# Two 16-head attention stages: order of the vector engine's side work, row sums inside the stage, and value products between the two half slots

## What was changed

In layer 0, VectorE reads its misc results ahead of the maxima of a slot instead of after them, the K projection moves from slot 5 to slot 4, and GpSimd's splitting of Q and K into parts starts at slots 3 and 5 instead of 4 and 7. In both layers the value products of a slot are issued after its first half (one bank of each kind) instead of after its second. In layer 4 all misc slots move by one. In both, the row sums (`bn_stats`) of a finished tile of X are taken in the four slots behind Y, and the small stage ahead of layers 1 and 5 no longer takes them.

```diff
-        SPLIT_AT = (4, 7)
+        SPLIT_AT = (3, 5)
...
         if causal:
-            at = {"HT": 0, "Q": 2, "MAX": (9, 14, 18, 3), "K": 5, "HEADS": (11, 15, 19, 6), "OT": 8, "Y": 13, "V": 17}
+            at = {"HT": 0, "Q": 2, "MAX": (9, 14, 18, 3), "K": 4, "HEADS": (11, 15, 19, 6), "OT": 8, "Y": 13, "V": 17}
         else:
-            at = {"HT": 0, "Q": 4, "QS": 6, "K": 8, "KS": 10, "MAX": (12, 20, 28, 2), "HEADS": (18, 24, 30, 14),
-                  "OT": 16, "Y": 22, "V": 26}
+            at = {"HT": 1, "Q": 5, "QS": 7, "K": 9, "KS": 11, "MAX": (13, 21, 29, 3), "HEADS": (19, 25, 31, 15),
+                  "OT": 17, "Y": 23, "V": 27}
...
-                    for j in range(QUADS):
-                        for v in range(NV):
-                            slot = PER_QUAD * j + PVS[v][3]
-                            if slot == u and b.exp:
-                                pv(b, 0, j, v)
-                            if slot == u + SLOTS and b.finish:
-                                pv(b, -1, j, v)
+                        if n == 0:
+                            for j in range(QUADS):
+                                for v in range(NV):
+                                    slot = PER_QUAD * j + PVS[v][3]
+                                    if slot == u and b.exp:
+                                        pv(b, 0, j, v)
+                                    if slot == u + SLOTS and b.finish:
+                                        pv(b, -1, j, v)
...
+            def sums_of_rows(b, t):
+
+                tile = b.at(TPS, t - TPS)
+                dve.wait_ge(misc_free, misc_index(b, ("Y",)) + 1)
+                nc.vector.bn_stats(halves[:, tile, :], X[:, tile, :])
+
             def body(dve, b):
                 for u in range(SLOTS):
+                    turned = [(what, misc_base(b) + n) for n, (slot, what) in enumerate(misc_uses(b))
+                              if slot == u and what[0] in ("HEADS", "Y")]
+                    if causal:
+                        for what, index in turned:
+                            misc_keep(b, what, index)
                     if b.maxes:
                         maxima(b, u)
...
+                    if not causal:
+                        for what, index in turned:
+                            misc_keep(b, what, index)
+                    if b.finish and 0 < u - at["Y"] <= TPS:
+                        sums_of_rows(b, u - at["Y"] - 1)
...
-            layernorm_stats(nc, f"l{n}", X, halves, stats, summed=n in (0, 2, 3, 4))
+            layernorm_stats(nc, f"l{n}", X, halves, stats, summed=n < 6)
```

More of the change, by code:

```diff
@@ L187, with attention16 @@
               ((0, 2, 0), (1, 2, 2 * P)))
-def attention16(nc, tag, io, X, stats, identity, causal, rope, biased):
+def attention16(nc, tag, io, X, halves, stats, identity, causal, rope, biased):
     with Stage(nc, tag) as s:
@@ L739, in maxima, with misc_keep @@
                     last.then_inc(max_done, 1)
+            def misc_keep(b, what, index):
+                dve.wait_ge(misc_full, index + 1)
+                if what[0] == "HEADS":
+                    normalise(b, what[1])
+                else:
+                    x = X[:, b.tiles(-1), :].rearrange("p t c -> p (t c)")
+                    if biased:
+                        dve.wait_ge(biased_x, b.at(1, 0))
+                    nc.vector.tensor_tensor(x, x, misc[:, :], ALU.add).then_inc(misc_free, 1)
+            def sums_of_rows(b, t):
+                tile = b.at(TPS, t - TPS)
+                dve.wait_ge(misc_free, misc_index(b, ("Y",)) + 1)
+                nc.vector.bn_stats(halves[:, tile, :], X[:, tile, :])
             def body(dve, b):
                 for u in range(SLOTS):
+                    turned = [(what, misc_base(b) + n) for n, (slot, what) in enumerate(misc_uses(b))
[3 more added lines that the diff above has]
+                            misc_keep(b, what, index)
                     if b.maxes:
                         maxima(b, u)
[L745 to L755, removed]
+                    if not causal:
[3 more added lines that the diff above has]
+                        sums_of_rows(b, u - at["Y"] - 1)
                     if u == SLOTS // 2 and b.project_next:
@@ L3079, in build @@
         for n in layers:
-            layernorm_stats(nc, f"l{n}", X, halves, stats, summed=n in (0, 2, 3, 4))
+            layernorm_stats(nc, f"l{n}", X, halves, stats, summed=n < 6)
             if n in (0, 4):
                 sub = {k[3:]: v for k, v in io.items() if k.startswith(f"a{n}_")}
-                attention16(nc, f"l{n}", sub, X, stats, identity, causal=(n == 0), rope=(n == 4), biased=(n == 0))
+                attention16(nc, f"l{n}", sub, X, halves, stats, identity, causal=(n == 0), rope=(n == 4), biased=(n == 0))
             elif n in (1, 3):
```

## The computation

```python
x = x + attn_a0(layernorm(x))   # layer 0: 16 heads of 8, causal, biases
x = x + ffn(layernorm(x))       # layer 1: mixture of experts
x = x + attn_b0(layernorm(x))   # layer 2: window attention
x = x + ffn(layernorm(x))       # layer 3
x = x + attn_a1(layernorm(x))   # layer 4: 16 heads of 8, rope, no mask
x = x + mix(layernorm(x))       # layer 5: channel mix
x = x + delta(layernorm(x))     # layer 6: gated delta rule
x = x + mix(layernorm(x))       # layer 7

def attn(x):                    # one of the two
    q, k, v = x @ w_q, x @ w_k, x @ w_v            # (B, T, 16, 8) each
    s = einsum('bhqd,bhkd->bhqk', q, k) / sqrt(8)  # layer 0: masked above the diagonal
    return (softmax(s) @ v).reshape(B, T, C) @ w_out
```

## Baseline

| | before |
|---|---|
| median of 3 runs | 4722.77 us (4721.4 to 4724.99) |
| profiled execution, its own time | 4724.2 us |
| its span | 4722.4 us |
| PE busy (matmul) | 3682.5 us, 78% |
| DVE busy (VectorE) | 3120.5 us, 66% |
| ACT busy (ScalarE) | 2317.5 us, 49% |
| POOL busy (GpSimd) | 1914.5 us, 41% |
| mean granted TensorE clock | 0.884 |

### Its profile

One profiled execution on the slowest core, in us unless ns is written; L12 is line 12 of the kernel. 1 busy time (PEld: TensorE's weight loads), 2 busy tenths in 40 slices (PEclk: granted clock), 3 DMA queues, 4 the chain that ended last, 5 costly groups with the idle time before them and its releaser, 6 DMA issues. The chain is left out here.

```text
span 4722.4 us, 166652 instructions
## 1 busy us (share of the span) xinstructions
PE 3682.5 (78%) x69308; PEld 2254.8 (48%) x69310; DVE 3120.5 (66%) x7343; ACT 2317.5 (49%) x5046; POOL 1914.5 (41%) x2850
## 2 busy tenths in 40 slices
PE   4888884384999999982757999999668799875555
PEld 2444443381555555552741333333346688862224
DVE  5778764354666666643466888888576456537877
ACT  1767671252555555530533777778545333225443
POOL 2555541664555555524643232231112243304441
PEclk9999995696999999985876999999878799987777
DMA  2112216120000000021221111111002211030001
GB/s 78 62 62 66 62 39 89 56 77 27 2 2 2 2 2 2 2 17 52 61 74 50 49 48 51 48 48 36 3 27 81 76 45 45 18 83 18 27 18 38
DMA packets 254930, 194.42 MB, mean 41 GB/s; under 512 B 81794, under 2 KB 223043, under 8 KB 254531
## 3 DMA queue, kind: packets, MB, share of 16 engines
q1 hardware_dynamic: 245826, 171.19, 13.6%
q0 software_dynamic: 8704, 17.91, 1.1%
HBM read 115.21 MB, written 73.28 MB: 40 GB/s over the span
## 5 line engine op out<-in xcount | busy, mean ns | idle before, releaser
L738 DVE TENSOR_REDUCE l_M<-l_max_bank 128x1 f32<-128x512 f32 (+2 forms) x1792 | 977.5, 607 | 272.3 <-PE l_max_bank L521 140.9
L690 ACT ACTIVATE l_probs<-l_exp_bank 128x512 f32<-128x512 f32 x1664 | 898.6, 598 | 266.9 <-PE l_exp_bank L550 256.0
L521 PE MATMUL l_max_bank<-l_KS,l_QS 48*128 48x512 bf16 (+3 forms) x2048 | 547.0, 357 | 85.9 <-DMA l_KS<-l_parts_dram 59.3
L504 PE MATMUL l_out_bank<-l_probs,l_V 128*32 128x256 f32 (+2 forms) x6656 | 535.8, 394 | 37.2 <-ACT l_heads_out L641 36.2
L550 PE MATMUL l_exp_bank<-l_QS,l_KS 49*128 49x512 bf16 (+3 forms) x2048 | 539.0, 345 | 0.3
L521 PEld LDWEIGHTS l_max_bank<-l_KS,l_QS 48*128 48x128 bf16 x2048 | 143.3, 95 | 404.5 <-DVE l_M L738 173.6
L420 POOL TENSOR_SCALAR_AFFINE_SELECT l_probs<-l_probs 128x256 f32<-128x256 f32 x512 | 198.7, 406 | 307.6 <-ACT l_probs L690 303.5
L1890 DVE TENSOR_REDUCE l_M<-l_max_bank 128x4 f32<-128x512 f32 x256 | 175.6, 686 | 135.9 <-PE l_max_bank L1704 135.9
L504 PEld LDWEIGHTS l_out_bank<-l_probs,l_V 128*32 128x32 f32 x6656 | 134.6, 108 | 253.8 <-ACT l_probs L690 125.6
L459 POOL TENSOR_TENSOR l_qk<-l_qk,l_cos 128x512 f32<-128x512 f32 x32 | 40.7, 1271 | 514.7 <-ACT l_rot L659 514.6
L1550 POOL TENSOR_TENSOR l_rms<-l_rms,l_minus_half 128x20 f32<-128x20 f32 x64 | 227.2, 3550 | 5.4
(11 more groups left out here) (424 smaller groups left out, 10420.5 us busy)
## 6 DMA issues: line engine op xcount, KB each, us to landing
l_parts_dram<-l_parts SPq DMA_DIRECT2D x64, 384.0 KB, 2.5
l_QS<-l_parts_dram SPq DMA_DIRECT2D x128, 96.0 KB
l_KS<-l_parts_dram SPq DMA_DIRECT2D x128, 96.0 KB
l_kqv_dram<-l_in_out SPq DMA_DIRECT2D x16, 768.0 KB, 3.6
l_core_ring<-l_kqv_dram SPq DMA_DIRECT2D x48, 256.0 KB, 3.5
l_rows<-main_sorted_in SPq DMA_DIRECT2D x152, 64.5 KB, 1.8
l_QS<-l_parts_dram SPq DMA_DIRECT2D x128, 64.0 KB
l_KS<-l_parts_dram SPq DMA_DIRECT2D x128, 64.0 KB
```

The source lines that it names most:

```text
L504: last = nc.tensor.matmul(out_bank[STRIP * h:STRIP * (h + 1), q0:q1], V[:, par, kb, 4 * j + h, :], probs[:, n, h % 2, col + q0:col + q1], ...
L521: return nc.tensor.matmul(max_bank[:, max_head(b, u, g) % MAX_RING, col:col + W[t]], QS[64 * g:64 * g + ROWS, to, i, t * P:(t + 1) * P], K ...
L690: nc.scalar.activation(probs[:, n, EXP_ORDER[h], :], exp_bank[:, e % EXP_RING, :], ACT.Exp, scale=float(D) ** -0.5).then_inc(exp_done, 1)
L738: last = nc.vector.reduce_max(heads[:, :, parity, t], scores_of[:, :, col:col + W[t]], AX.X)
```

## Measured

Run time went up by 0.97%.

| | before | after |
|---|---|---|
| median | 4723.53 us (4721.4 to 4724.99, 4 runs) | 4767.25 us (4760.52 to 4777.3, 4 runs) |
| ratio, 95% interval | | 1.0097 (1.0081 to 1.0112) |
| span of the profiled execution | 4722.4 us | 4758.8 us |

The account below looks back on a forecast made before the run. Layers 0 and 4 were taken to be paced by TensorE, VectorE and ScalarE taking turns at rings of three banks, none full. The sum was 4723 - 28 + 8 - 11 - 10 = 4682 us, between 4650 and 4714 us.

Parts of the forecast that it names:

- Products in the middle feed the reductions more evenly: Layer 4: value products between a slot's two maxima banks take back a tenth of VectorE's 104 us of starving, -10 us.
- The way to a slower kernel that was named: Layers 0 and 4: waits for copied heads and GpSimd's masks grow, about 32 + 64 us, ending at 4775 us; held unlikely.
- Row sums: Small stages ahead of layers 1 and 5 lose about 14 us each, -28 us; layer 4's attention gives back +8 us.
- Order in layer 0: Layer 0: VectorE's addition to X ahead of two reductions frees the misc bank about 1.1 us sooner a sequence, -11 us.

## Looking back

### Why the prediction was wrong

The main cause is the place of the value products, in the middle of a slot instead of at its end. With them back at the end in both attentions, and the slot table of layer 4 that served the middle position put back too, the rest of the change makes the kernel 1% faster (4668.8 us) instead of 1% slower (4767.3 us). In the changed kernel the row sums left the two small stages, -25.6 us; layer 0 ended 1.2 us later, a gain of 37.6 us from its new order and a loss of 38.8 us from the middle position; and layer 4 took 60.5 us longer. In one of layer 4's periods TensorE was busy for 48.95 us instead of 47.21 us with the same products, and idle for 4.2 us instead of 2.7 us.

- **"Products in the middle feed the reductions more evenly: -10 us."** This step failed, in sign. Moved alone in layer 4, the products made the kernel 1.4% slower (4786.3 us) and the stage 70 us longer. In the changed kernel VectorE starved for 43.7 us in 300 us instead of 39.1 us. The argument counted when VectorE gets banks and not what TensorE pays. In the middle they leave the score products before and after a slot boundary as one run of four only where no misc product (a projection, a transpose or the output product) stands at the boundary; 16 times a sequence one does, and splits them in two pairs, at 0.64 us instead of 0.54 us. With the misc products moved to the middle as well, beside the value products, TensorE's busy time went back to 47.23 us, the regular period fell from 53.1 to 51.3 us and the kernel to 4730.9 us, 36 us of the stage.
- **What was overlooked: the misc slots of layer 4, all one later.** The prediction gave the shift no price. It brings GpSimd's work on K over VectorE's normalisation of a coming sequence, which stayed at slot 16: 1.7 us became 2.2 us in the changed kernel, 2.5 us with the misc products in the middle, and 2.95 us with the value products of layer 4 alone back at the end. TensorE's wait right behind it was 0.83 us before, and 1.22, 1.92 and 2.58 us in these three. With the normalisation two slots later, on top of the misc products in the middle, the stage fell from 916.7 to 889.9 us, 2.5 us below that of before. These two parts, 36 and 27 us, cover the 60 us that layer 4 had lost. The second was measured on top of the first; in the changed kernel itself the normalisation was not moved alone.
- **The way to a slower kernel that was named, at 4775 us: the waits for the copied heads and for the masks.** The measured time lies near it, but by chance; by its own terms it comes to 4723 + 96 - 39 = 4780 us, and the changed kernel paid something else. With the products moved alone the wait for the heads grew from 1.8 to 4.2 us a sequence; in the changed kernel the shifted misc products covered it (1.3 us). The wait for the masks in layer 0 was 8.7 us in 500 us before, 26.0 us in the changed kernel, and 20.9 us with the products at the end and the layer 38.8 us shorter, so it does not set the two apart.
- **Row sums: -28 us, +8 us back.** Right in mechanism: the small stages fell by 12.8 us each, 25.6 us together, a little less than forecast, and in layer 4 the sums cost 2.3 us of the stage. VectorE had the room that its idle time showed. What they cost in layer 0 was not measured apart.
- **Order in layer 0: -11 us.** Mis-sized. With the products at the end the layer ends 37.6 us earlier than before, with its row sums done inside. The term took 11 us of a wait of 18.4 us without saying why, that of the transposed maxima for the addition to X; in 500 us it left TensorE idle for 17.1 us. A second wait of the same kind was not priced, the transposes of the normalised input held up by the normalised heads: 13.0 us in the same 500 us. With the new order both are gone. About 9 us of the gain may be the clock: before the change three sequences of layer 0 took 39.8 to 41.3 us instead of some 37.3 us, each with a stretch at 1.2 GHz. How much belongs to the reordering on VectorE and how much to the earlier K projection and splits was not parted. In the changed kernel none of the gain was seen, since the middle position took back 38.8 us (715.7 against 676.9 us).

### What to carry to other kernels

Where an instruction queue alternates between products of different shapes, count the alternations before and after a move: an order that is meant to space the consumers' work more evenly can cost more on the producer than it gives them. When a slot table is shifted, look for the work that did not shift with it, and for what it now runs beside. And when a change bundles several parts, expect a good part to be hidden by a bad one: here 1% of gain lay behind 2% of loss, and the total said only "slower".

### What was not expected of the hardware

- With the value products of layer 4 back at the end and its misc slots one later, TensorE stood for 2.58 us once in each sequence, and in all twelve sequences looked at, a stretch at 1.2 GHz began within about a microsecond of the end of that wait, with TensorE busy in it: 3.4 us long in six and 6.8 us in six. The longer one made a period of 53.1 us out of 51.8 us. In the changed kernel, with a wait of 1.22 us at the same place in every sequence, three of eleven had a stretch of 6.8 us and took 2.7 us longer than 53.1 us; before the change, with 0.83 us, none of the twelve from 2600 to 3200 us did. No run changed the length of the wait alone. The runs of the changed kernel spread more, too (4760.5 to 4777.3 us against 4721.4 to 4725.0 us).
- VectorE's `tensor_scalar` on 128x128 took 1.11 us for four clear of GpSimd, and 1.70 to 2.95 us beside it.
- Four half-row score products took 0.54 us in one run and 0.64 us as two pairs about a full-row product.
